# The beginning of an attention and feed-forward kernel in two rounds

## The edit

The first round takes context block 0 and x block 0 alone: load, statistics, inverse root, normalisation, transposes, k, q, v. Context blocks 1 to 3 are loaded behind the small vectors and the weights of the first pair, into places that segment 0 does not use at once. Their statistics and one further inverse root follow on VectorE; tile 12 and the statistics of x blocks 1 to 3 go into steps 0 to 3 of segment 0, the bias additions from steps 4 to 7 into 8 to 11. On TensorE the transposes of block 1 stand behind the first two scores; the others, k and v of blocks 1 to 3, and the transposes of x blocks 1 to 3 are jobs of segment 0 at steps 0, 2, 4, 6 and 8, each a cluster of three to four.

```diff
 def segment_jobs(t):
     if t == 0:
-        return [(2, ("lT", 1, 0)), (2, ("lT", 1, 1)), (4, ("q", 1)), (5, ("lT", 2, 0)), (6, ("lT", 2, 1)),
-                (7, ("k", 1, 0)), (9, ("lT", 3, 0)), (10, ("lT", 3, 1)), (11, ("v", 1, 0))]
+        jobs = [(0, ("k", 0, 1)), (0, ("v", 0, 1)), (0, ("cT", 2, 0)), (0, ("cT", 2, 1)),
+                (2, ("k", 0, 2)), (2, ("v", 0, 2)), (2, ("cT", 3, 0)), (2, ("cT", 3, 1)),
+                (4, ("k", 0, 3)), (4, ("v", 0, 3)), (4, ("lT", 1, 0)), (4, ("lT", 1, 1)),
+                (6, ("q", 1)), (6, ("lT", 2, 0)), (6, ("lT", 2, 1)), (6, ("k", 1, 0)),
+                (8, ("v", 1, 0)), (8, ("lT", 3, 0)), (8, ("lT", 3, 1))]
+        return jobs
...
-    order = [("cT", b, k) for b in range(SB) for k in range(KT)]
-    order += [("lT", 0, k) for k in range(KT)] + [("q", 0)]
-    order += [("k", 0, b) for b in range(SB)] + [("v", 0, b) for b in range(SB)]
+    order = [("cT", 0, k) for k in range(KT)] + [("lT", 0, k) for k in range(KT)]
+    order += [("k", 0, 0), ("q", 0), ("v", 0, 0)] + [("cT", 1, k) for k in range(KT)]
...
-            crow = e_flat[:, 0:ST * DM].rearrange("p (t d) -> p t d", d=DM)
+            cblocks = [e_flat[:, 4 * 2 * NB:5 * 2 * NB], acc[:, 1, :, :].rearrange("p h n -> p (h n)"),
+                       acc[:, 2, :, :].rearrange("p h n -> p (h n)"), e_flat[:, 5 * 2 * NB:5 * 2 * NB + DM]]
+            cblocks = [a.rearrange("p (t d) -> p t d", d=DM) for a in cblocks]
...
         def _(sp):
...
+            load_ctx(0)
             load_x(0)
...
             load_pair(0, 0)
+            load_ctx(1)
+            load_ctx(2)
+            sp.dma_start(cblocks[SB - 1][0:SLAST, 0, :], ctx_rows[0, (ST - 1) * P:S, :]).then_inc(in_ctx[SB - 1], 16)
             for b in range(1, NBS):
                 load_x(b)
...
         def _(act):
...
+            ctx_take(0)
+            lat_take(0)
+            k_take(None, 0, 0)
             q_take(None, 0)
-            for b in range(SB):
-                k_take(None, 0, b)
-            for b in range(SB):
-                v_take(None, 0, b)
+            v_take(None, 0, 0)
...
                     if t0 == 0:
-                        for b, k in {3: [(1, 0)], 4: [(1, 1)], 7: [(2, 0)], 8: [(2, 1)], 11: [(3, 0)], 12: [(3, 1)]}.get(st, []):
-                            take_T(("lT", b, k), latT, 0, NB)
-                        if st == 5:
+                        if st == 1:
+                            ctx_take(1)
+                        if st in (2, 4, 6):
+                            k_take(seg, 0, st // 2)
+                            v_take(seg, 0, st // 2)
+                        if st in (2, 4):
+                            ctx_take(st // 2 + 1)
+                        if st == 6:
+                            lat_take(1)
+                        if st == 8:
                             q_take(seg, 1)
-                        if st == 8:
+                            lat_take(2)
                             k_take(seg, 1, 0)
-                        if st == 12:
+                        if st == 10:
                             v_take(seg, 1, 0)
+                            lat_take(3)
                         continue
...
         def _(dve):
...
-            moments(0, crows + lrows[0:4], waits)
-            inverse_root((0, ST, 1.0, EPS), (ST, ST + 4, *twice))
-            normalise(0, crows[0:4], crows[0:4], ctx_norm)
-            normalise(4, crows[4:], crows[4:], ctx_norm)
-            normalise(ST, lrows[0:4], [z[:, t, :] for t in range(4)], lat_norm)
-            moments(ST + 4, lrows[4:], {4 * b: in_x[b + 1] for b in range(NBS - 1)})
-            inverse_root((ST + 4, LN3, *twice))
...
+            moments(ctx_at(0), crows[0:4] + lrows[0:4], {0: in_ctx[0], 4: in_x[0]})
+            inverse_root((ctx_at(0), lat_at(0), 1.0, EPS), (lat_at(0), ctx_at(4), *twice))
+            normalise(ctx_at(0), crows[0:4], crows[0:4], ctx_norm)
+            normalise(lat_at(0), lrows[0:4], [z[:, t, :] for t in range(4)], lat_norm)
+            moments(ctx_at(4), crows[4:], {4 * b: in_ctx[b + 1] for b in range(SB - 1)})
+            inverse_root((ctx_at(4), lat_at(4), 1.0, EPS))
+            normalise(ctx_at(4), crows[4:12], crows[4:12], ctx_norm)
+
+            def first_norms(st):
+                if st == 0:
+                    normalise(ctx_at(12), crows[12:], crows[12:], ctx_norm)
+                if 1 <= st < NBS:
+                    moments(lat_at(4 * st), lrows[4 * st:4 * st + 4], {0: in_x[st]})
+                if st == NBS - 1:
+                    inverse_root((lat_at(4), LN3, *twice))
...
-                    if t0 == 0 and 4 <= st < 4 + NBS:
-                        add_bias(st - 4)
+                    if t0 == 0:
+                        first_norms(st)
+                    if t0 == 0 and 8 <= st < 8 + NBS:
+                        add_bias(st - 8)
...
         def _(pe):
...
             for k in range(KT):
+                ctx_transpose(0, k)
+            for k in range(KT):
                 lat_transpose(0, k)
+            k_job(None, 0, 0, loaded(0, None))
             q_job(None, 0, loaded(0, None))
-            for k in range(KT):
-                await_taken(pe, ("cT", SB - 1, k))
-            for b in range(SB):
-                k_job(None, 0, b, loaded(0, None))
+            v_job(None, 0, 0, loaded(0, None))
             scores(Seg(0), 0)
             scores(Seg(0), 1)
-            for b in range(SB):
-                v_job(None, 0, b, loaded(0, None))
+            for k in range(KT):
+                ctx_transpose(1, k)
```

More of the change, by code:

```diff
@@ L71, in next, with ctx_at, lat_at @@
         return Seg(self.t0 + 1)
+def ctx_at(t):
+    return t if t < 4 else t + 4
+def lat_at(t):
+    return t + 4 if t < 4 else t + ST
 def first_of(p):
@@ L308, in _, with load_ctx @@
         def _(sp):
-            for b in range(SB - 1):
-                sp.dma_start(crow[:, 4 * b:4 * b + 4, :],
+            def load_ctx(b):
+                sp.dma_start(cblocks[b],
                              ctx_rows[0, b * NB:(b + 1) * NB, :].rearrange("(t p) d -> p t d", p=P)).then_inc(in_ctx[b], 16)
-            sp.dma_start(crow[0:SLAST, ST - 1, :], ctx_rows[0, (ST - 1) * P:S, :]).then_inc(in_ctx[SB - 1], 16)
             def load_x(b):
@@ L398, in _ @@
             for t in range(4, NT):
-                n = ST + t
+                n = lat_at(t)
                 pool.tensor_scalar(z[:, t, :], xacc[:, t, :], lnt[:, 1, n:n + 1], lnt[:, 3, n:n + 1],
@@ L460, in v_take, with ctx_take, lat_take @@
                     nc.scalar.copy(vb[0:SLAST, p % 2, ST - 1, :], ps_m[0:SLAST, bank_of(key), 0:P]).then_inc(job_taken[bank_of(key)], 1)
-            for b in range(SB):
+            def ctx_take(b):
                 for k in range(KT):
                     take_T(("cT", b, k), ctxT, 2, cols_of(b))
-            for k in range(KT):
-                take_T(("lT", 0, k), latT, 0, NB)
+            def lat_take(b):
+                for k in range(KT):
+                    take_T(("lT", b, k), latT, 0, NB)
+            ctx_take(0)
+            lat_take(0)
+            k_take(None, 0, 0)
             q_take(None, 0)
-            for b in range(SB):
-                k_take(None, 0, b)
-            for b in range(SB):
-                v_take(None, 0, b)
+            v_take(None, 0, 0)
             def w_take(m, j):
@@ L696, in _ @@
             dve.memset(vb[DH:P, :, ST - 1, :], 0.0).then_inc(padded, 1)
-            link(dve.memset(mv[:, ST - 1, :], 1.0))
-            crows = [crow[0:rows_of(t), t, :] for t in range(ST)]
+            link(dve.memset(mv[:, ctx_at(ST - 1), :], 1.0))
+            crows = [cblocks[t // 4][0:rows_of(t), t % 4, :] for t in range(ST)]
             lrows = [xacc[:, t, :] for t in range(NT)]
-            waits = {4 * b: in_ctx[b] for b in range(SB)}
-            waits[ST] = in_x[0]
-            moments(0, crows + lrows[0:4], waits)
             twice = (1.0 + EPS, EPS * EPS)
-            inverse_root((0, ST, 1.0, EPS), (ST, ST + 4, *twice))
-            normalise(0, crows[0:4], crows[0:4], ctx_norm)
-            normalise(4, crows[4:], crows[4:], ctx_norm)
-            normalise(ST, lrows[0:4], [z[:, t, :] for t in range(4)], lat_norm)
-            moments(ST + 4, lrows[4:], {4 * b: in_x[b + 1] for b in range(NBS - 1)})
-            inverse_root((ST + 4, LN3, *twice))
-            dve.scalar_tensor_tensor(out=lnt[:, 3, ST + 4:LN3], in0=mv[:, ST + 4:LN3, 0], scalar=-1.0,
-                                     in1=lnt[:, 1, ST + 4:LN3], op0=ALU.mult, op1=ALU.mult).then_inc(lat_root, 1)
+            moments(ctx_at(0), crows[0:4] + lrows[0:4], {0: in_ctx[0], 4: in_x[0]})
[12 more added lines that the diff above has]
+                    inverse_root((lat_at(4), LN3, *twice))
+                    dve.scalar_tensor_tensor(out=lnt[:, 3, lat_at(4):LN3], in0=mv[:, lat_at(4):LN3, 0], scalar=-1.0,
+                                             in1=lnt[:, 1, lat_at(4):LN3], op0=ALU.mult, op1=ALU.mult).then_inc(lat_root, 1)
             def w_scales(w):
```

(9 more changed lines are left out.)

## What the kernel has to compute

```python
# x: (1, 2048, 256), context: (1, 1601, 256); 16 heads of 64; float32
lat = layernorm(layernorm(x)) * ln_l_w + ln_l_b
ctx = layernorm(context) * ln_c_w + ln_c_b
q = lat @ Wq;  k, v = split(ctx @ Wkv)               # by heads
attn = softmax(clip(q @ k.T / 8, -11, 11))
x = x + tanh(g_xattn) * ((attn @ v) @ Wo + bo)
x = x + tanh(g_ffn) * quantised_ffn(layernorm(x))    # gate, up (256 -> 768), down (768 -> 256)
```

## Baseline

| what | value |
|---|---|
| median of three runs | 1179.05 us |
| the profiled execution's own time | 1177.91 us |
| its span in the profile | 1176.1 us |
| TensorE (PE) busy | 1097.8 us, 93% |
| VectorE (DVE) busy | 973.2 us, 83% |
| ScalarE (ACT) busy | 621.3 us, 53% |
| mean granted TensorE clock | 0.983 of full |
| TensorE in the chain that ended last | 83% |

### One profiled run, no edit

How to read it: one execution, slowest core, us unless ns; L and a number is a source line. 1 busy time by engine, 2 the same in 40 slices (tenths; PEclk the granted TensorE clock), 3 DMA queues, 4 the chain that set the end, 5 groups by cost and what they waited for, 6 DMA issues and landing times.

```text
span 1176.1 us, 20635 instructions
## 1 busy us (share of the span) xinstructions
PE 1097.8 (93%) x8548; PEld 506.4 (43%) x8548; DVE 973.2 (83%) x1324; ACT 621.3 (53%) x719; POOL 29.6 (3%) x41
## 2 busy tenths in 40 slices
PE   3999999999999999999999999999999998999049
PEld 2443344434443444344434443444333332787049
DVE  7467978797879788988989888987888899849996
ACT  3555555555555555555555555555555555449652
POOL 1200000000000000000000000000000000003200
PEclk9999999999999999999999999999999999999579
DMA  5000300010001000100010001000000000000002
GB/s 168 1 1 2 117 1 20 1 37 2 20 1 37 1 20 2 37 1 20 1 37 1 20 1 38 1 20 1 19 10 11 11 11 10 1 1 1 0 1 72
DMA packets 27324, 22.24 MB, mean 19 GB/s; under 512 B 8477, under 2 KB 23006, under 8 KB 27230
## 3 DMA queue, kind: packets, MB, share of 16 engines
q1 hardware_dynamic: 27230, 20.92, 5.9%
HBM read 18.55 MB, written 2.22 MB: 18 GB/s over the span
## 4 chain that ended last, share of the span: by engine, by line
PE 83%; DVE 8%; ACT 5%; issue 4%; DMA 1%; SPq 0%; POOL 0%; POOLq 0%; DVEq 0%; ACTq 0%
PE ps L1106 29%; PE ps L1090 28%; PE ps L991 5%; PE ps L1042 4%; PE ps L999 4%; PE ps L1008 4%; PE ps L1206 3%; PE ps L1251 3%; DVE acc L750 2%; PE ps L1019 1%; DVE gt L918 1%; ACT z L580 1%; ACT z L582 1%; PE ps L980 1%; DVE e_buf L794 1%
## 5 line engine op out<-in xcount | busy, mean ns | idle before, releaser
L510 ACT ACTIVATE e_buf<-ps 128x1024 f32<-128x1024 f32 x416 | 426.4, 1025 | 311.6 <-PE ps L1090 311.6
L1106 PE MATMUL ps<-e_buf,vb 64*64 64x512 f32 x3328 | 435.6, 593 | 4.4 <-DVE e_buf L794 4.2
L750 DVE TENSOR_TENSOR acc<-acc,e_buf 128x1024 f32<-128x1024 f32 (+1 forms) x352 | 427.6, 1215 | 0.0
L794 DVE TENSOR_SCALAR e_buf<-e_buf 128x1024 f32<-128x1024 f32 x416 | 283.6, 682 | 100.6 <-ACT e_buf L510 100.3
L1106 PEld LDWEIGHTS ps<-e_buf,vb 64*64 64x64 f32 x3328 | 119.9, 133 | 243.0 <-issue 211.0
L1090 PE MATMUL ps<-qb,kb_even 64*64 64x512 f32 x1664 | 215.9, 589 | 1.3 <-ACT e_buf L510 1.3
L1090 PE MATMUL ps<-qb,kb_odd 64*64 64x512 f32 x1664 | 216.0, 589 | 0.0
L1090 PEld LDWEIGHTS ps<-qb,kb_even 64*64 64x64 f32 x1664 | 63.6, 133 | 115.2 <-issue 113.6
L1090 PEld LDWEIGHTS ps<-qb,kb_odd 64*64 64x64 f32 x1664 | 63.8, 133 | 114.7 <-issue 114.4
L786 DVE TENSOR_TENSOR xacc<-ps,xacc 128x512 f32<-128x512 f32 x60 | 41.4, 691 | 56.3 <-PE ps L1042 56.3
L1206 PE MATMUL ps<-hT,wgu 128*128 128x512 f32 x288 | 67.7, 396 | 0.1
(11 more groups left out here) (122 smaller groups left out, 627.8 us busy)
## 6 DMA issues: line engine op xcount, KB each, us to landing
rden<-inv_rows SPq DMA_DIRECT2D x62, 128.0 KB, 2.9
xacc<-in_x_dram SPq DMA_DIRECT2D x4, 512.0 KB, 8.0
wst<-in_L_xattn_Wkv_dram SPq DMA_DIRECT2D x16, 128.0 KB, 2.7
out_dram<-z SPq DMA_DIRECT2D x7, 256.0 KB, 2.2
e_buf<-in_ctx_dram SPq DMA_DIRECT2D x3, 512.0 KB, 4.7
wst<-in_L_xattn_Wq_dram SPq DMA_DIRECT2D x8, 128.0 KB, 2.8
wo_raw<-in_L_xattn_Wo_dram SPq DMA_DIRECT2D x8, 128.0 KB, 3.3
den_spread<-den_row SPq DMA_DIRECT2D x62, 2.0 KB, 1.7
```

What stands on the lines that cost most here:

```text
L510: nc.scalar.activation(e_buf[:, g % E_BUFS, :, :], sc[:, g % 2, :, :], ACT.Exp, scale=float(DH) ** -0.5).then_inc(exp_done, 1)
L750: dve.tensor_tensor(acc[0:r, t0 % 3, :, :], a, e_buf[0:r, (ST * t0 + st) % E_BUFS, :, :], ALU.add).then_inc(summed, 1)
L794: dve.tensor_scalar(tile, tile, EXP_LO, EXP_HI, ALU.max, ALU.min).then_inc(clip_done, 1)
L1106: ins = pe.matmul(ps_o[DH * h:DH * h + DH, half, :], vb[rows, p % 2, st, DH * h:DH * h + DH], e_buf[rows, g % E_BUFS, h, :], start=(st == ...
```

## On the chip

About level: a run takes 0.2% less time than it did.

The changed kernel takes 1177.51 us (median of 20 runs, 1176.67 to 1178.60), the kernel before 1179.82 us in the same comparison (20 runs, 1177.61 to 1182.23). The ratio is 0.998, with a 95% interval of 0.9974 to 0.9987: 0.2% faster. The two traces lie closer together, 1175.3 against 1176.1 us. How far medians can be trusted here: the kernel before, measured against itself later, had medians of 1180.24 (10 runs) and 1178.67 us (13 runs).

What follows compares the result with a forecast made beforehand. TensorE was taken to bound the kernel from its first transposes on, so only its idle holes count. 4 + 1.3 us won and 5 lost left about 0.3 us ahead: 1178.7 us, within 1174 to 1184.

Steps and rivals of the forecast that it cites:

- Transposes start near 12.2, 4 us earlier: Kernel start: x block 0's statistics about 3.3 us earlier, nine aggregations fewer save about 0.7; 4 us won.
- The hole before the second pair of scores: TensorE's idle stretch at 41 us, where the first exponential comes behind all evacuations, goes; 1.3 us won.
- The holes of the first round should stay near 2: First round, 20 to 30 us, where TensorE stood 2.23 us: idle time stays near 2 us, nothing won.
- Five clusters of jobs: Work of blocks 1 to 3: each cluster's third job waits for ScalarE behind an exponential, about 0.8 us each; 4 us lost.
- The bias additions make the clip late: Additions of 1.22 us each move to steps 8 to 11, so the clip falls behind; about 1 us lost.
- The slow transposes at the start should cost about the same: First transposes, 24 in 5.58 us against 8 in 1.10 later: cost about unchanged.
- The slower rival: Context blocks 1 to 3 land late, VectorE clips late; TensorE waits some 5 us more, 1184 us; slower by over 0.3%: 0.25.

## Looking back

### Why the prediction came out right, and by which errors

The main cause of the outcome: x block 0 is loaded second instead of fifth, and TensorE starts 3.64 us earlier (12.59 instead of 16.23 us). That counts in full; with the load order alone put back, the start was at 16.28 us and the kernel took 4.06 us more, 1181.57 us. Together with the holes of the old first round that went (3.4 us) it would have made the kernel some 7 us faster. Most of this was given back in segment 0, above all by GpSimd. It normalises x blocks 1 to 3, and the change moves that work from a time when VectorE is idle into a time when it is busy. The first two tiles took 1.91 and 2.61 us instead of 0.56, TensorE waited 3.17 us, its clock fell to half, and the next transposes and values took 1.6 us more. With these twelve tiles normalised on VectorE instead, the kernel took 1172.91 us: 4.6 of the 1177.51 us hang on this, less some 0.4 us by which that trace was ahead in the first round.

Step by step, as the prediction had it:

- "Transposes start near 12.2, 4 us earlier": right, 3.64 us in the trace (3.16 from the load order, 0.5 from the smaller first round), and 4.06 us of kernel time when the load order was put back.
- The hole before the second pair of scores goes, 1.3 us: right.
- "The holes of the first round should stay near 2": too cautious. The waits of TensorE for ScalarE there, 0.9 and 1.2 us in total, went as well: behind the transposes of x block 0 stands the projection of k, which can run while their result is taken.
- Five clusters of jobs in which the third job waits 0.8 us for ScalarE, 4 us: mis-sized. Five waits for ScalarE are there, but they last 1.4, 0.7 and 0.3 us in total, together 2.4.
- The bias additions make the clip late, 1 us: wrong. TensorE never waited for a clip in segment 0.
- "The slow transposes at the start should cost about the same": about right. Sixteen of them are slow now (3.88 us) and the next eight take 1.09, together 0.6 us less than 24 in 5.58; the projection of k behind them takes 2.38 instead of 1.98 us.
- The normalisation on GpSimd was in no term. This is the step that failed. The 0.57 us of a tile was measured beside an idle VectorE and does not hold beside a busy one: with VectorE paused, four tiles took 0.55 us each; as soon as it went on, they took up to 3.09.
- The slower rival (VectorE late, TensorE waits 5 us) had the size of the hole, but not its cause: VectorE clipped the first tile at 24.61 us, right behind the exponential, and was not waited for.

So 1178.7 was close to 1177.51 by luck, because errors cancelled: losses put 2.6 us too high (clusters, bias) and gains 2.1 us too low (old holes) stood against 4.8 us of GpSimd and half clock that were missing. With these put right, and the start at 3.64 instead of 4 us, the sum comes to about 0.1 us lost, where the traces show 0.8 us won; of this difference the slow transposes explain 0.2 us, the rest is open.

In the two traces the gain is 0.63 us when segment 1 begins (its first projection of k at 75.42 instead of 76.05 us) and 0.8 us at the end; between the medians it is 2.3 us. The rest lies in executions of the kernel before that are slower than the profiled one, and part of it may be noise: measured against itself, that kernel had medians of 1180.24 and 1178.67 us. One thing that varies was seen: a second profiled execution of it, at 1178.75 us, started its transposes at 17.49 us, 1.26 us later, because its loads landed later. The three variants of the changed kernel with the new load order started at 12.53 to 12.88. That the start varies less because it waits for half the bytes (by the loads 1.0 instead of 2.1 MB) is likely, but four traces do not show it. The slowest executions of the kernel before also had a lower granted clock (0.978 instead of 0.983). Where in the kernel they lose it stays open.

### What to carry to other kernels

Cost an operation of GpSimd by what VectorE does at the time it will run, not by its row in a profile where VectorE was idle; when a change moves it, look first at which engine will be busy beside it. When work is moved out of an idle beginning into a full stage, a wait of TensorE can cost twice: the one of 3.17 us was followed by matmuls at half clock that cost 1.6 us more, while behind those of up to 0.71 us in the same trace the clock stayed up. And what a first chain waits for should be first in the load queue: here the place of three loads was worth nearly all of the earlier start.

### What the runs showed of the hardware

GpSimd and VectorE do not share evenly. A tile of 128x256 took GpSimd 0.55 us alone and 1.91 to 3.09 us beside VectorE's clips and additions. Of VectorE's own instructions only some grew, an addition from 1.22 to 1.50 us and a clip from 0.69 to 0.89. The Trainium skill, "SBUF — State Buffer", section "SBUF: two separate sides", says that GpSimd and a VectorE instruction that runs in a two-port mode or reads two inputs from SBUF contend for one pair of ports: whoever starts first has it locked for its whole instruction, and the other blocks. The additions here have two such inputs, and the traces agree that GpSimd is held; which of VectorE's instructions took the lock no run here tells. One blocking instruction is not enough, though: a tile of 3.09 us is some 2.5 us late, and the longest instruction of VectorE beside it took 1.50. From 44.9 to 47.9 us VectorE ended an addition, then did a clip and another addition, all beside one tile.

TensorE's granted clock has two levels in these rows, 1.00 (2.4 GHz) and 0.50 (1.2 GHz). It fell after a wait of 3.17 us in the changed kernel; after waits of 1.64 and 0.43 us with eight transposes between them where VectorE was paused; and, in the kernel before with 50 matmuls put ahead of its first transposes, once after waits of 2.04 and 0.52 us and again after one of 1.15 us, with work between them. It read 1.00 behind waits of 1.15 and 1.32 us in the profile of the kernel before, and behind the place of the 3.17 us wait when 24 matmuls that nobody needs filled it. The first transposes of every kernel without matmuls ahead of them took about 0.24 us each instead of 0.14, though the granted clock reads 1.00 there; with matmuls ahead of them they took 0.14, so at the very start the durations tell more than that column. How long the slow start lasts differs: the projection of k behind the transposes took 1.99 to 3.06 us in four traces of the changed kernel and its variants, 1.98 us later on.
